# Top-2's GpSimd sum taken one block ahead of its write, rwkv's VectorE reordered, gate weights loaded earlier

## What was changed

In top-2, GpSimd's step for block u now adds the raw row to block u (`whole`) and then issues the write of block u - 1 (`send`), where it did both for block u; the blocks run one step further, and there are eight output buffers in place of four. In rwkv, VectorE's step for batch b puts the update of X for batch b - 1 behind b's scans, the statistics of b - 1 ahead of b's reciprocal, and their aggregation behind it. `Moments.take` is split in two for that. The first layer's gate weights are loaded behind the first piece of X, where they were behind the eighth. Two semaphores of top-2's gate weights become one.

```diff
--- before.py
+++ after.py
@@ -219,6 +219,16 @@
         apart(dve, self.sh.x_done, n - B + 1, self.sh.passed)
         self.take(dve, n, 1, b, slice(0, TP), u)
 
+    def stats_of(self, dve, layer, b, u):
+        if inside(b):
+            n = layer * B + b
+            apart(dve, self.sh.x_done, n - B + 1, self.sh.passed)
+            self.spread(dve, n, 1, b, slice(0, TP), u)
+
+    def gather_of(self, dve, layer, b, u):
+        if inside(b):
+            self.gather(dve, layer * B + b, 1, slice(0, TP), u)
+
     def scale(self, pool, layer, b, u):
         if layer < len(LAYERS) and inside(b):
             self.rstd(pool, layer, b, 1, b, slice(0, TP), u)
@@ -247,11 +257,16 @@
             self.rstd(pool, 0, c, FB, FB * c, slice(0, FB * TP), c % 2)
 
     def take(self, dve, n, count, b, tiles, u):
-
+        self.spread(dve, n, count, b, tiles, u)
+        self.gather(dve, n, count, tiles, u)
+
+    def spread(self, dve, n, count, b, tiles, u):
         apart(dve, self.scaled, n - count, self.sh.passed)
         for t in range(tiles.stop):
             i = dve.bn_stats(self.st[:, u, t, :], self.sh.X[:, bass.ds(TP * b + t, 1), :])
         i.then_inc(self.stats, count)
+
+    def gather(self, dve, n, count, tiles, u):
         apart(dve, self.stats, n + count, self.sh.passed)
         for t in range(tiles.stop):
             i = dve.bn_aggr(self.mv[:, u, t, :], self.st[:, u, t, :])
@@ -376,7 +391,7 @@
     CHUNKS = (0, P, 2 * M1 - P)
     RING = 16
     NAMES = 8
-    YR = 4
+    YR = 8
 
     def __init__(self, sh, tag, w, dispatch, mem):
         self.sh, self.w, self.dispatch = sh, w, dispatch
@@ -479,7 +494,7 @@
 
         def centre_gate():
             pe.wait_ge(w.gate_in, 32)
-            pe.wait_ge(w.centre_made, 1)
+            pe.wait_ge(w.gate_steps, 1)
             pe.matmul(self.pw[0][:, 0:E], w.centre[:, :], w.gate_raw[:, :], start=True, stop=True).then_inc(w.centred, 1)
 
         def centre_up(e):
@@ -507,7 +522,7 @@
         turn(1)
         if not self.run:
             centre_gate()
-        pe.wait_ge(w.gate_done, 1)
+        pe.wait_ge(w.gate_steps, 2)
         for k in range(B):
             if 0 < k < B - 1:
                 turn(k + 1)
@@ -605,7 +620,7 @@
             xT(k)
             if not self.run and k == 1:
                 act.wait_ge(w.centred, 1)
-                act.activation(w.gate[:, :], self.pw[0][:, 0:E], ACT.Copy).then_inc(w.gate_done, 1)
+                act.activation(w.gate[:, :], self.pw[0][:, 0:E], ACT.Copy).then_inc(w.gate_steps, 1)
             if k in self.EXP_AFTER:
                 gate_exp(self.EXP_AFTER.index(k))
         for r in range(len(self.EXP_AFTER), self.ROUNDS):
@@ -819,7 +834,7 @@
         sh, d = self.sh, self.dispatch
         sh.start(pool, self.layer * B)
         if not self.run:
-            pool.tensor_scalar(self.w.centre[:, :], sh.ident[:, :], 1.0, -1.0 / C, ALU.mult, ALU.add).then_inc(self.w.centre_made, 1)
+            pool.tensor_scalar(self.w.centre[:, :], sh.ident[:, :], 1.0, -1.0 / C, ALU.mult, ALU.add).then_inc(self.w.gate_steps, 1)
         pool.wait_ge(d.blanked, 16 * len(d.region))
         for r in range(self.ROUNDS):
             n = self.ROUNDS * self.run + r
@@ -828,11 +843,14 @@
                 pool.indirect_dma_start(d.region[self.run], bass.IndirectOffsetOnAxis(ap=self.slot[:, t:t + 1], axis=0),
                                         sh.rows[:, t, :], None).then_inc(self.sent, 16)
 
+        def whole(i, u):
+            apart(pool, self.y_done, self.count(i, u), sh.passed)
+            y = self.y[:, u % self.YR, :]
+            pool.tensor_tensor(y, y, self.xs[:, u % self.RING, 0:C], ALU.add).then_inc(self.y_summed, 1)
+
         def send(i, u):
             m, v = self.ring(i, u, 0, self.RING)
-            apart(pool, self.y_done, self.count(i, u), sh.passed)
             y = self.y[:, u % self.YR, :]
-            pool.tensor_tensor(y, y, self.xs[:, m, 0:C], ALU.add).then_inc(self.y_summed, 1)
             apart(pool, self.y_summed, self.count(i, u), sh.passed)
             at = self.xs[:, m, META + 3:META + 4].bitcast(U32)
             pool.indirect_dma_start(d.y[self.run], bass.IndirectOffsetOnAxis(ap=at, axis=0), y, None,
@@ -840,9 +858,11 @@
 
         def step(i, u):
             if self.block(i, u):
-                send(i, u)
-
-        self.blocks(pool, step, 0, self.NBLK - 1)
+                whole(i, u)
+            if self.block(i, u, -1):
+                send(i, u - 1)
+
+        self.blocks(pool, step, 0, self.NBLK)
         if not self.run:
             for c in range(XC):
                 sh.moments.scale_loaded(pool, self.layer + 1, c)
@@ -883,7 +903,7 @@
         self.gate_raw, self.gate = mem.take("t2_gate_in", [P, E]), mem.take("t2_gate", [P, E])
         self.centre = mem.take("t2_centre", [P, P])
         self.gate_in = sh.gates_in
-        self.centre_made, self.centred, self.gate_done = sh.sem("t2_centre_made"), sh.sem("t2_centred"), sh.sem("t2_gate_done")
+        self.gate_steps, self.centred = sh.sem("t2_gate_steps"), sh.sem("t2_centred")
         self.split = None
         self.kept = {}
         w = self.w[:, :].rearrange("p (e n) -> p e n", e=E)
@@ -1412,8 +1432,10 @@
         two = lambda t: t[:, :, :, :].rearrange("p e k c -> p (e k c)")
         self.parts = [(one(self.w1_hi), one(self.w1_lo), "ec_w1"), (two(self.w2_hi), two(self.w2_lo), "ec_w2")]
 
+    def sync_gate(self, sp):
+        sp.dma_start(self.gate[:, :], self.sh.args["ec_gate"]).then_inc(self.gate_in, 16)
+
     def sync(self, sp):
-        sp.dma_start(self.gate[:, :], self.sh.args["ec_gate"]).then_inc(self.gate_in, 16)
         self.split.sync(sp)
 
     def ready(self, pe):
@@ -1553,19 +1575,24 @@
         sh, X = self.sh, self.sh.X
 
         def mix(b, u):
+            last = lambda part: part(dve, self.layer + 1, b - 1, 1 - u)
             td = self.td[:, 0:1].to_broadcast([P, T])
             dve.wait_ge(self.ek_done, b + 1)
             dve.tensor_tensor(self.ekv[:, u, :], self.pkv[u][:, T:2 * T], self.ek[:, u, :], ALU.mult).then_inc(self.ekv_done, 1)
             dve.tensor_tensor_scan(self.den[:, u, :], td, self.ek[:, u, :], 0.0, ALU.mult, ALU.add)
             dve.wait_ge(self.ekv_done, b + 1)
             dve.tensor_tensor_scan(self.num[:, u, :], td, self.ekv[:, u, :], 0.0, ALU.mult, ALU.add).then_inc(self.scans_done, 1)
+            if inside(b - 1):
+                update(b - 1, 1 - u)
             dve.wait_ge(self.scans_done, b + 1)
             dve.wait_ge(self.er1_done, b + 1)
 
             dve.scalar_tensor_tensor(out=self.under[:, u, :], in0=self.den[:, u, :], scalar=1e-8, in1=self.er1[:, u, :],
                                      op0=ALU.add, op1=ALU.mult).then_inc(self.under_done, 1)
+            last(sh.moments.stats_of)
             dve.wait_ge(self.under_done, b + 1)
             dve.reciprocal(self.over[:, u, :], self.under[:, u, :]).then_inc(self.over_done, 1)
+            last(sh.moments.gather_of)
             dve.wait_ge(self.over_done, b + 1)
             need(dve, self.out_done, b - 1)
             dve.tensor_tensor(self.z[:, u, :], self.num[:, u, :], self.over[:, u, :], ALU.mult).then_inc(self.z_done, 1)
@@ -1576,11 +1603,11 @@
             dve.tensor_tensor(x, x, self.po[u][:, 0:TP * C].rearrange("p (t c) -> p t c", t=TP), ALU.add).then_inc(sh.x_done, 1)
 
         def step(s, u):
-            self.moments_next(dve, s - 2, u)
             if inside(s):
                 mix(s, u)
-            if inside(s - 1):
+            if isinstance(s, int) and s == B:
                 update(s - 1, 1 - u)
+                sh.moments.moments_of(dve, self.layer + 1, s - 1, 1 - u)
 
         sh.start(dve, self.x0)
         dve.wait_ge(self.w_in, 32)
@@ -2170,6 +2197,8 @@
             part = [slice(c * NT // XC, (c + 1) * NT // XC) for c in range(XC)]
             for c in range(XC):
                 sp.dma_start(sh.X[:, part[c], :], args["x"][:, part[c], :]).then_inc(sh.x_loaded[c], 16)
+                if c == 0 and choice_w is not None:
+                    choice_w.sync_gate(sp)
             if choice_w is not None:
                 choice_w.sync(sp)
             for n in range(len(layers)):
```

## The computation

```python
x = x + 0.5 * _L0_ffn_ref(_layernorm(x))          # choice: each expert picks its tokens
x = x + _L0_attn_ref(_layernorm(x), ...)          # rwkv
x = x + 0.5 * _L0_ffn_ref(_layernorm(x))          # choice
x = x + 0.5 * _L1_ffn_ref(_layernorm(x))          # top-2
x = x + _L1_attn_ref(_layernorm(x), ...)          # mlstm
x = x + 0.5 * _L1_ffn_ref(_layernorm(x))          # top-2

# rwkv, per batch, scanned over the 256 tokens
den = den * td + exp(k)
num = num * td + exp(k) * v
out = sigmoid(r) * (num / (den + 1e-08)) @ Wo.T

# top-2: 8 experts, M = 176, two experts a token
hidden = silu(x @ w_g) * (x @ w_u)
y = sum over the token's two experts of gate * (hidden @ w_d)
```

## Baseline

| what | before |
|---|---|
| median of 3 runs | 1953.0 us (1940.47 to 1953.73) |
| the profiled execution, its own time | 1945.8 us |
| its span | 1944.1 us |
| TensorE busy over the span | 1520.0 us (78%) |
| VectorE busy | 1370.7 us (71%) |
| GpSimd busy | 1112.2 us (57%) |
| ScalarE busy | 1026.9 us (53%) |
| mean granted TensorE clock | 0.864 |
| rwkv, 395 to 585 us | VectorE busy 164.35, GpSimd 147.22, TensorE 141.98 us of 190 |
| last top-2 layer, 1750 to 1825 us | TensorE busy 70.89, VectorE 53.10, ScalarE 49.02, GpSimd 46.26 us of 75; granted clock 1.00 |

### Profiler output for the unedited kernel

How to read it: one execution, slowest core, us unless ns; L and a number is a source line. 1 busy time by engine, 2 the same in 40 slices (tenths; PEclk the granted TensorE clock), 3 DMA queues, 4 the chain that set the end, 5 groups by cost and what they waited for, 6 DMA issues and landing times.

```text
span 1944.1 us, 39738 instructions
## 1 busy us (share of the span) xinstructions
PE 1520.0 (78%) x10450; PEld 1380.1 (71%) x10450; DVE 1370.7 (71%) x4037; ACT 1026.9 (53%) x2524; POOL 1112.2 (57%) x1749
## 2 busy tenths in 40 slices
PE   5399999577773999996629999276999986189995
PEld 5389999566652999996519888275777765088884
DVE  6759899688886688886737667455677757367663
ACT  2288888423221888882126666124657641056663
POOL 3527787768872255532765666512668764746665
PEclk9999999789985999995669999656889875589998
DMA  5011110090001110102121221301112201122210
GB/s 173 23 44 34 30 33 18 19 249 0 0 1 34 38 36 33 33 7 90 49 63 50 59 56 39 87 8 68 60 62 77 67 22 36 54 61 59 55 45 8
DMA packets 93268, 96.18 MB, mean 49 GB/s; under 512 B 12072, under 2 KB 75709, under 8 KB 92576
## 3 DMA queue, kind: packets, MB, share of 16 engines
q1 hardware_dynamic: 83168, 76.70, 14.0%
q0 software_dynamic: 9920, 17.35, 2.8%
HBM read 63.75 MB, written 33.78 MB: 50 GB/s over the span
## 4 chain that ended last, share of the span: by engine, by line
PE 40%; POOL 19%; DVE 18%; issue 15%; ACT 5%; DMA 2%; SPq 1%; POOLq 1%; DVEq 0%; ACTq 0%
POOL out_x L838 4%; POOL top_y L835 4%; POOL rt_y L838 4%; POOL rt_rows L828 3%; PE banks L1065 3%; PE banks L1078 3%; PE banks L1067 3%; PE banks L1066 3%; DVE rwkv_over L1568 3%; PE banks L1079 3%; PE banks L1080 3%; PE banks L1100 3%; DVE bnstats L253 2%; PE banks L1050 1%; ACT mlstm_log_decay L1847 1%
## 5 line engine op out<-in xcount | busy, mean ns | idle before, releaser
L1285 DVE TENSOR_TENSOR choice_hlo<-choice_h,choice_hhi 128x512 fp32r<-128x512 f32 x256 | 172.0, 712 | 48.0 <-ACT choice_hhi L1162 47.2
L1154 ACT ACTIVATE choice_h<-banks 128x512 f32<-128x512 f32 x256 | 152.5, 600 | 60.5 <-PE banks L1067 47.8
L828 POOL DMA_INDIRECT rt_rows<-X,top_slot x128 | 127.4, 996 | 90.8 <-DVE top_slot L751 52.4
L781 DVE SCALAR_TENSOR_TENSOR top_h<-top_silu,top_xs,banks 128x176 f32<-128x176 f32 x364 | 128.0, 393 | 34.5 <-ACT top_silu L628 33.2
L1065 PE MATMUL banks<-choice_xin_hi,ec_w_hi 128*128 128x256 f32 x512 | 146.1, 285 | 6.1 <-ACT choice_xin_lo L1147 4.7
L1078 PE MATMUL banks<-choice_hhi,ec_w_hi 128*128 128x256 f32 x512 | 145.6, 284 | 3.2 <-DVE choice_hlo L1285 3.0
L628 ACT ACTIVATE top_silu<-banks,top_xs 128x352 f32<-128x352 f32 x182 | 101.0, 555 | 88.2 <-PE banks L547 87.2
L1162 ACT ACTIVATE choice_hhi<-choice_h 128x512 fp32r<-128x512 f32 x256 | 146.6, 625 | 0.0
L1066 PE MATMUL banks<-choice_xin_lo,ec_w_hi 128*128 128x256 f32 x512 | 144.1, 281 | 0.0
L1067 PE MATMUL banks<-choice_xin_hi,ec_w_lo 128*128 128x256 f32 x512 | 144.1, 281 | 0.0
L1080 PE MATMUL banks<-choice_hhi,ec_w_lo 128*128 128x256 f32 x512 | 143.0, 279 | 0.0
(11 more groups left out here) (305 smaller groups left out, 5551.8 us busy)
## 6 DMA issues: line engine op xcount, KB each, us to landing
choice_token_row<-choice_tokens SPq DMA_DIRECT2D x64, 256.0 KB, 3.2
mlstm_run_row<-mlstm_run SPq DMA_DIRECT2D x32, 512.0 KB, 3.7
rt_rows<-rt_blank SPq DMA_DIRECT2D x2, 6188.0 KB, 35.8
top_xs<-rt_rows SPq DMA_DIRECT2D x182, 68.0 KB, 1.9
X<-in_x SPq DMA_DIRECT2D x8, 512.0 KB, 6.9
ec_stage<-in_ec_w SPq DMA_DIRECT2D x2, 2048.0 KB, 11.0
X<-rt_y SPq DMA_DIRECT2D x8, 512.0 KB, 7.0
rt_rows<-X,top_slot POOLq DMA_INDIRECT x128, 2.3
```

What stands on the lines that cost most here:

```text
L828: pool.indirect_dma_start(d.region[self.run], bass.IndirectOffsetOnAxis(ap=self.slot[:, t:t + 1], axis=0), sh.rows[:, t, :], None).then_in ...
L1154: act.activation(self.h[:, c, :], self.ph[c][:, :], ACT.Gelu).then_inc(self.gelu_done, 1)
L1285: dve.tensor_tensor(flat(self.hlo), self.h[:, c, :], flat(self.hhi).bitcast(F32), ALU.subtract).then_inc(self.hlo_done, 1)
```

## A guess before measuring

It took GpSimd, then TensorE, to bound top-2, and VectorE, then GpSimd, to bound rwkv. Savings of 27 (top-2) + 8 (rwkv) + 4 (start) = 39 us gave 1914 us, between 1890 and 1940; faster by over 1% with 0.76.

## Timing with the edit

The edit saved 3.7% of the run time.

The change makes the kernel faster: 1880.08 us (median of 10 runs, 1867.43 to 1898.7) against 1953.36 us (median of 10 runs, 1931.69 to 1961.05), a ratio of 0.9627 with a 95% interval of 0.9576 to 0.9678. That is 73 us, where the prediction had 39 and a range that ended at 1890 us.

A forecast was written before the change was run, and what follows sets the result against it.

The forecast's parts named there:

- The rival that the 0.88 us is a fixed cost of a write on GpSimd: Top-2: a write costs GpSimd 0.88 us after any instruction, so 2.37 us stays; about 1955 us, no chance of its own.
- a denser TensorE in rwkv would be granted a lower clock: Rwkv, second half of the same rival: lower TensorE clock, time about 1955 us, slower by a hair; no separate chance.
- the discount: Top-2: at most 45 us cut to about 27 for TensorE-limited stretches, each layer's start and a later last write.
- TensorE becomes the limit at 2.1 to 2.2 us: Top-2: if the 0.88 us shrinks to about 0.4, GpSimd needs about 1.9 us a block and TensorE limits.
- eight buffers only keep VectorE from waits for landings which the pace causes: Top-2: the eight output buffers only spare VectorE waits for landings that GpSimd's pace causes; no size of their own.
- the 18 us that the prediction had named before its discount: Rwkv: the new order fills VectorE's 12.2 us wait and a few tenths more per batch, perhaps 18 us; 8 counted.
- GpSimd's chain is close behind: Rwkv: once moments come early, GpSimd runs without a pause and limits the batches, so 8 us of perhaps 18.
- the 4 expected: Start: gate weights land by about 8 us instead of 17.15, first scores come at about 13; 4 us saved.
- its estimate of the first scores at 13 us: Start: with the weights early, the first piece's moments and scale hold the scores back to about 13 us.

## Looking back

### Why the prediction was right in its mechanisms and wrong in its sizes

**The main cause.** In the top-2 layers GpSimd set the pace of every block: it issued a write (1.00 us), added the next block's raw row (0.48 us), and then stood still for 0.88 us until its own sum had completed and the write could go. With the write a block behind the sum, the writes come 2.11 us apart in place of 2.37 and 2.39 (means over each layer), and the stretches that hold the two layers are 22.1 and 22.0 us shorter, 44 of 73 us. The kernel after with sum and write of one block put back together, eight buffers kept, took 1920.37 us, 40 us more; with four buffers and the new order it took 1878.63 us, the same as the 1880.08 us of the whole change.

**The rival that the 0.88 us is a fixed cost of a write on GpSimd** (and that a denser TensorE in rwkv would be granted a lower clock, so that the kernel would be no faster) was wrong. In rwkv's middle the granted clock was 0.95 before (420 to 530 us) and 1.00 after (415 to 525 us). After the change the time ahead of a write is 0.37 us, and where GpSimd has a backlog it is 0.17 us. One such backlog, in the last top-2 layer of the kernel after (timeline: start us, us, what, idle before):

```profile
1786.35 1.00 POOL L856 DMA_INDIRECT out_x<-top_y,top_xs  x1 [0.17 <-POOL top_y L849]
1787.36 0.48 POOL L849 TENSOR_TENSOR top_y<-top_y,top_xs 128x128 f32<-128x128 f32 x1
1788.01 1.00 POOL L856 DMA_INDIRECT out_x<-top_y,top_xs  x1 [0.17 <-issue]
```

That is 1.66 us a block, so what waiting for the own sum cost was 2.37 - 1.66 = 0.71 us of each block. The Trainium skill (GPSIMD Engine Reference, Instruction dispatch) says that an instruction on this engine completes when its writes have drained on all eight of the engine's cores, and that this holds back only what waits on its semaphore; the traces agree with the second half, since the same pair of instructions costs 0.71 us less when the write waits for an older sum; no run here shows the eight cores.

**The step that failed in top-2** is the discount: GpSimd's saving was put at most at 0.25 us on each of 182 blocks, 45 us, and then cut to 27 us, for stretches that TensorE was said to limit already, each layer's start, and a last write that leaves about a microsecond later. Stretches that TensorE limits were not there. Every write of the kernel before followed the last after 2.35 us in the first of the two layers and 2.37 us in the second, but for three intervals in one and two in the other (2.7 to 4.0 us). From the first write of a layer to its last the change takes off 23.7 and 25.5 us (0.26 and 0.28 us a block); the first write comes 1.6 and 3.5 us later after the event at which the layer's stretch begins. That is all of the discount: 5 us in place of 18, and 44 us in place of 27. The kernel before's own trace had it in one row: 91 writes whose first starts at 1719.9 us and whose last at 1935.3 us, 2.39 us apart on average. TensorE was busy for 94.5% of a window in the last layer, which looks like a limit; it was TensorE's instructions at 2.1 to 2.2 us a block under a pace of 2.37.

**That TensorE becomes the limit at 2.1 to 2.2 us** was right (2.11 and 2.16 us between its blocks, and busy for 97% of the first layer's 203 us), and so was that eight buffers only keep VectorE from waits for landings which the pace causes: with the new order and four buffers these waits were 0.3 us in all, where they were 59 us in the kernel before.

**In rwkv** VectorE was the limit, as said, and filling its wait between the update of X and the statistics was the gain: with the old order put back alone the kernel took 1899.92 us and the batches went from 5.31 back to 5.80 us; with the statistics moved behind the reciprocal, next to their aggregation, but still away from the update, they were 5.36 us. The gain was 16.7 us by the traces, from the first reciprocal to the next layer's routing (20 us between the medians with and without the new order), not 8: nearly the 18 us that the prediction had named before its discount. The step that failed is the claim that GpSimd's chain is close behind and keeps ten of the eighteen microseconds. At the lengths that its instructions had in the kernel before, that chain takes some 5.6 us (5.80 us less the 0.19 us a batch that GpSimd waited for moments between 420 and 530 us), and yet GpSimd runs at 5.31 us with the same instructions. Its lengths depend on what VectorE runs beside it. The instruction on the variance (128x2) went from a mean of 509 to 191 ns: before it ran beside the scan of the numerator, now it runs beside the update of X. The one on the sigmoid's divisor (128x256) went from 407 to 778 ns: it now runs beside the scan of the denominator. The sum of the chain at its old lengths thus does not bound the new schedule. VectorE's instructions pay too: while GpSimd worked on the sigmoid's divisor, the scan of the denominator took 0.87 us in place of 0.68. The Trainium skill (GPSIMD Engine Reference, Specifications) says that GpSimd shares its SBUF interfaces with VectorE and that VectorE's instructions with two SBUF inputs contend for them. The traces agree in the main: the two scans and the product z (numerator times reciprocal), all with two inputs in SBUF, went from means of 681, 665 and 429 ns to 862, 812 and 741 ns, while the update of X, one of whose inputs is in PSUM, did not (413 and 389 ns). One instruction with two SBUF inputs did not either, the one that multiplies the denominator with the sigmoid's divisor (425 and 411 ns); the timeline has only small instructions of GpSimd (128x2) beside it. Whether GpSimd alone would allow a shorter batch than 5.31 us stays open: with one of its instructions left out the batches fell to 5.00 us and VectorE set them, but VectorE's instructions had become shorter by the smaller overlap, which both readings allow.

**At the start** the reasoning was right, and 6 us came for the 4 expected: the first scores moved from 18.4 to 12.2 us. The prediction subtracted two different events, the weights' landing at 17.15 us and its estimate of the first scores at 13 us. With the weights' load put back behind the eighth piece, the first chosen tokens were issued at 84.52 us again, against 78.40 us.

**The range** ended at 1890 us and thus left out the case in which no term is discounted: 45 + 18 + 4 = 67 us, or 1886 us. The stretches that the change touches gave 69.5 us, and the 67 us were to be had from the same rows.

### What to carry to other kernels

Where one engine works on an item in two dependent instructions, put the second a turn behind the first: the wait for the own result, here 0.71 us of 2.37, is paid at each item, and it is worth its full size while the engine sets the pace. Before you discount a saving, read the interval between successive items over the whole stage; if it is constant, as the 2.35 and 2.37 us were here, no stretch of it has another limit to discount for, and waits for full rings elsewhere can be the shadow of the engine that sets the pace. When you ask what the next limit is, do not add up an engine's instruction lengths from a schedule that you are about to change, since they hold contention with the other engine. And compare the same stretch in other kernels that share its code before you give all of a difference to the change: 2.5 of the 19.2 us were not rwkv's.

### What was not expected of the hardware

The kernel's times spread by more than two of the three parts of the change are worth (1867.43 to 1898.7 us for the kernel after), and in the profiled executions most of the spread lies in mlstm, which the change does not touch. There it goes with TensorE's granted clock. From mlstm's gate bias to the last group of the last routing's transposes (start:end us, length, busy us of PE, PEld, DVE, ACT, POOL with the number of instructions, then the granted clock, DMA share and GB/s), in the kernel before:

```profile
1268.28:1660.61 392.33, 320.84 (x2173) 280.84 (x2174) 261.27 (x833) 190.03 (x552) 211.11 (x355) 0.75 0.15 50
```

in the profiled execution of the kernel after:

```profile
1219.49:1630.29 410.80, 338.69 (x2173) 295.13 (x2174) 267.17 (x835) 190.97 (x552) 206.44 (x353) 0.71 0.14 47
```

and in that of the kernel with four buffers and the new order:

```profile
1223.21:1602.36 379.15, 310.63 (x2173) 269.61 (x2174) 258.10 (x833) 189.58 (x552) 210.84 (x353) 0.77 0.15 51
```

The 2173 matmuls are the same and keep TensorE busy for 338.7 us at a granted clock of 0.71 and for 310.6 us at 0.77; busy time times clock is about 240 us in all three. Of the 31.6 us between the last two lengths 28.1 us are TensorE's busy time. Four other kernels of this case lie between them, 384.0 to 393.8 us at 0.76 to 0.74. Why one execution is granted less than another is open. The 18.5 us of mlstm between the kernel before and the kernel after are why their profiled executions show 52 us of the 73 us (spans of 1944.1 and 1891.8 us), and the 31.6 us are why the one with four buffers reads 1864.0 us of span. A stretch that the change touches is to be compared by itself. The denser top-2 layers did not cost clock to speak of: the first of them was granted 0.97 in the kernel before (1016 to 1241 us) and 0.99 in the kernel after (989 to 1192 us), though TensorE's busy share rose from 90% to 97%.
